# A two-layer transformer on one core: the norms' first products placed in the neighbouring blocks, their variances ahead of their spreads, earlier copies of the layer 0 sums, and rounded expert weights made by ScalarE

## The edit

Attention 0 gets four more products that centre X in place at its start; ScalarE copies them back. Its last DVE copy is split into halves; the products with the output weights run at its end, in its own PSUM banks: full rows for the first batch, 96 rows of OC and then the fresh OALL for the second. So the last four heads' rows go through no DMA. The norm after it adds the centred X while it copies to SBUF. The copies of OUT (it 0 to 6) stand three clamps earlier in VectorE's order. The norms n0m and n1m run inside the expert blocks, without a barrier before them; the adds of the experts' last sums wait each for their own group, and the loads for attention 1 are issued at the end of the experts' block. All norms take four variances, then four spreads. In the experts of layer 0, ScalarE in place of GpSimd rounds the weights of chunks 8 to 45, and VectorE in place of GpSimd makes the low part of the last group.

```diff
-def attention_l0(nc, X, shared, OC, kept, load_ahead):
+def attention_l0(nc, X, shared, OC, kept, load_ahead, consts, C, output, centred):
 
     NT = len(TILES0)
-    RING, LAG, VALUES = 3, 2, B
+    RING, LAG, VALUES = 3, 2, 2 * B
     STEPS = NT * HQ
     QP, KP, WV = shared.QP, shared.KP, shared.WV
     pack_loaded = shared.pack_loaded
...
-        ring = [pb(f"a0_ring{r}", S) for r in range(RING)]
+        ring = C + [pb("a0_ring2", S)]
...
                 keep(NIT - 2)
-                keep(NIT - 1)
...
+                def centre_input(b):
+
+                    if B + b >= RING:
+                        pe.wait_ge(ring_read, B + b - RING + 1)
+                    for half in range(2):
+                        at = b * S + half * GW
+                        last = nc.tensor.matmul(ring[(B + b) % RING][:, half * GW:(half + 1) * GW], consts["centre"][:], X[:, at:at + GW],
+                                                start=True, stop=True)
                     last.then_inc(ring_filled, 1)
 
...
+                            if it == NIT - 1 and T == NT - 1 and j == 0:
+                                pe.wait_ge(ring_read, step(NIT, 0, 0))
+                                output.centre_weights(pe, ring[2])
                             if half is not None and half <= (WIDTH0[T] - 1) // GW:
                                 weigh(it, T, half)
+                pe.wait_ge(output.weights_kept, 1)
+                for n in range(2):
+                    pe.wait_ge(kept[n], (NIT // 2 - n) * HQ * 16)
+                for g in range(NG):
+                    weights, outputs = output.first_term(g)
+                    last = nc.tensor.matmul(ring[g // 2][:, g % 2 * GW:(g % 2 + 1) * GW], weights, outputs,
+                                            start=True, stop=(g < NG // 2), skip_group_check=True)
+                    if g < NG // 2:
+                        last.then_inc(centred, 1)
+                for g in range(NG // 2, NG):
+                    pe.wait_ge(out_read, NIT + g - NG // 2)
+                    weights, outputs = output.last_term(OALL[:, (NIT - 1) % 2], g)
+                    nc.tensor.matmul(ring[g // 2][:, g % 2 * GW:(g % 2 + 1) * GW], weights, outputs,
+                                     start=False, stop=True, skip_group_check=True).then_inc(centred, 1)
...
+                for b in range(B):
+                    act.wait_ge(ring_filled, B + b + 1)
+                    nc.scalar.activation(X[:, b * S:(b + 1) * S], ring[(B + b) % RING][:], ACT.Copy).then_inc(ring_read, 1)
...
+                output.keep_weights(act, ring[2])
...
-                        if T == 1 and it:
-                            copy_out(it - 1)
-                copy_out(NIT - 1)
+                            if T == 1 and j == 0 and it:
+                                copy_out(it - 1)
+                for half in range(2):
+                    at = slice(half * GW, (half + 1) * GW)
+                    dve.wait_ge(pv_done, NIT * NT)
+                    dve.wait_ge(kept[(NIT - 1) % 2], (NIT - 1) // 2 * HQ * 16)
+                    nc.vector.tensor_copy(OALL[:, (NIT - 1) % 2, at], OUT[:, at]).then_inc(out_read, 1)
...
+    def centre(self, pe, g, Y):
+
+        self.nc.tensor.matmul(self.C[g][:], self.consts["centre"][:], Y[:, g * GW:(g + 1) * GW], start=True, stop=True)\
+            .then_inc(self.centred, 1)
+
+    def square(self, act, g):
+
+        act.wait_ge(self.centred, self.base + g + 1)
+        self.nc.scalar.activation(self.Q[g][:], self.C[g][:], ACT.Square).then_inc(self.squared, 1)
+
+    def keep(self, dve, g):
+
+        dve.wait_ge(self.squared, self.base + g + 1)
+        self.nc.vector.tensor_copy(self.CS[g][:], self.C[g][:]).then_inc(self.kept, 1)
+
+    def keep_with_input(self, dve, g):
+
+        dve.wait_ge(self.centred, self.base + g + 1)
+        self.nc.vector.tensor_tensor(self.CS[g][:], self.C[g][:], self.of_x(g), ALU.add).then_inc(self.kept, 1)
+
+    def square_kept(self, act, g):
+
+        act.wait_ge(self.kept, self.base + g + 1)
+        self.nc.scalar.activation(self.Q[g][:], self.CS[g][:], ACT.Square).then_inc(self.squared, 1)
+
+    def variance(self, pe, g):
+
+        pe.wait_ge(self.squared, self.base + g + 1)
+        for t in range(GW // P):
+            last = self.nc.tensor.matmul(self.S[g][:, t:t + 1], self.Q[g][:, t * P:(t + 1) * P], self.consts["mean_of"][:],
+                                         start=True, stop=True)
+        last.then_inc(self.variances, 1)
+
+    def deviation(self, act, g):
+
+        act.wait_ge(self.variances, self.base + g + 1)
+        self.nc.scalar.activation(self.dev_of[:, g], self.S[g][:, 0:GW // P], ACT.Sqrt, bias=self.consts["eps"][:]).then_inc(self.dev, 1)
...
+    def spread_inverse(self, pe, g):
+
+        pe.wait_ge(self.inv, self.base + g + 1)
+        for t in range(GW // P):
+            last = self.nc.tensor.matmul(self.S[g][:, t * P:(t + 1) * P], self.inv_of[:, g, t:t + 1].to_broadcast([P, P]),
+                                         self.consts["ident"][:], start=True, stop=True)
+        last.then_inc(self.spread, 1)
+
+    def rescale(self, dve, g):
+
+        dve.wait_ge(self.spread, self.base + g + 1)
+        dve.wait_ge(self.kept, self.base + g + 1)
+        self.nc.vector.tensor_tensor(self.of_x(g), self.CS[g][:], self.S[g][:], ALU.mult).then_inc(self.done, 1)
...
-                variance_of(0)
-                for g in range(1, NG):
-                    variance_of(g)
-                    spread_inverse(g - 1)
-                    if ahead is not None and g >= 2:
-                        ahead.logits_of(pe, g - 2, done, base + g - 1, C[g - 2])
-                spread_inverse(NG - 1)
+                        weights, outputs = update.final_term(g)
+                        nc.tensor.matmul(C[g][:], weights, outputs, start=False, stop=True, skip_group_check=True).then_inc(norm.centred, 1)
+                for g in range(NG):
+                    norm.variance(pe, g)
+                for g in range(NG):
+                    norm.spread_inverse(pe, g)
                 if ahead is not None:
-                    for g in range(NG - 2, NG):
-                        ahead.logits_of(pe, g, done, base + g + 1, C[g])
+                    for g in range(NG):
+                        ahead.logits_of(pe, g, norm, C[g])
...
+                for g in range(NG):
+                    if update is not None:
+                        norm.square(act, g)
+                    else:
+                        norm.square_kept(act, g)
+                for g in range(NG):
+                    norm.deviation(act, g)
...
-                for g in range(NG):
-                    dve.wait_ge(squared, base + g + 1)
-                    nc.vector.tensor_copy(CS[g][:], C[g][:]).then_inc(kept, 1)
-                invert(0)
-                for g in range(1, NG):
-                    invert(g)
-                    rescale(g - 1)
-                rescale(NG - 1)
-                dve.wait_ge(done, base + NG)
+                for g in range(NG):
+                    if update is not None:
+                        norm.keep(dve, g)
+                    else:
+                        norm.keep_with_input(dve, g)
+                for g in range(NG):
+                    norm.invert(dve, g)
+                for g in range(NG):
+                    norm.rescale(dve, g)
+                norm.finish(dve)
...
+    def first_term(self, g):
+
+        rows = slice(0, P if g < NG // 2 else (NQUAD - 1) * HQ * HD)
+        return self.centred_weights[rows, 0], self.OC[rows, g * GW:(g + 1) * GW]
+
+    def last_term(self, sums, g):
+
+        return self.centred_weights[:, 1], sums[:, (g - NG // 2) * GW:(g - NG // 2 + 1) * GW]
...
         raw, high, low = self.RAW[c % NRAW], self.WH[c % NSLOT], self.WL[c % NSLOT]
         pool.wait_ge(self.w_loaded[c % NRAW], (c // NRAW + 1) * 16)
-        if c >= NSLOT:
-            pool.wait_ge(self.down_done, (c - NSLOT + 1) * NG)
         self.nc.gpsimd.tensor_copy(high[:], raw[:]).then_inc(self.w_high, 1)
-        if c < NSLOT:
-            pool.wait_ge(self.w_high, c + 1)
-            self.nc.gpsimd.tensor_tensor(low[:], raw[:], high[:].bitcast(F32), ALU.subtract).then_inc(self.w_low_pool, 1)
+        pool.wait_ge(self.w_high, c + 1)
+        self.nc.gpsimd.tensor_tensor(low[:], raw[:], high[:].bitcast(F32), ALU.subtract).then_inc(self.w_low_pool, 1)
+
+    def split_high(self, act, c):
+
+        act.wait_ge(self.w_loaded[c % NRAW], (c // NRAW + 1) * 16)
+        act.wait_ge(self.down_done, (c - NSLOT + 1) * NG)
+        self.nc.scalar.activation(self.WH[c % NSLOT][:], self.RAW[c % NRAW][:], ACT.Copy).then_inc(self.w_rounded, 1)
 
     def split_low(self, dve, c):
 
         raw, high, low = self.RAW[c % NRAW], self.WH[c % NSLOT], self.WL[c % NSLOT]
-        dve.wait_ge(self.w_high, c + 1)
+        dve.wait_ge(self.w_rounded, c - NSLOT + 1)
...
-        return n % NG == 3
+        return n % NG == 3 and n < N - NG
...
```

(162 more changed lines are left out.)

62 lines of the change are left out of this document (19 added, 43 removed).

## The computation

```python
def _layernorm(x, axis=-1, eps=1e-05):
    m = jnp.mean(x, axis=axis, keepdims=True)
    v = jnp.var(x, axis=axis, keepdims=True)
    return (x - m) / jnp.sqrt(v + eps)
...
    def _L0_attn_ref(q, Wq, Wk, Wv, Wo, gamma):
...
        dist = jnp.maximum(q_norm - 2.0 * qk + jnp.swapaxes(k_norm, -2, -1), 0.0)
        scores = jnp.exp(-gamma[None, :, None, None] * SCALE * dist)
        mask = jnp.triu(jnp.ones((Sq, Sq), dtype=bool), k=1)
        scores = jnp.where(mask, scores, 0.0)
        out = jnp.einsum('bhst,bhtd->bhsd', scores, vh)
        out = out.transpose(0, 2, 1, 3).reshape(Bq, Sq, H * D)
        return out @ Wo
...
        def _mlp(x, gw, uw, dw):
            return jax.nn.silu(x @ gw.T) * (x @ uw.T) @ dw.T
...
        expert_out = jax.vmap(lambda gw_, uw_, dw_: _mlp(x, gw_, uw_, dw_))(Wg, Wu, Wd)
        routed = jnp.einsum('eth,te->th', expert_out, rw)
        shared = _mlp(x, Sg, Su, Sd)
        out = (routed + shared).reshape(B, S, H)
...
    x = _layernorm(x + _L0_attn_ref(x, ...), axis=-1)
    x = _layernorm(x + _L0_ffn_ref(x, ...), axis=-1)
    x = _layernorm(x + _L1_attn_ref(x, ...), axis=-1)
    x = _layernorm(x + _L1_ffn_ref(x, ...), axis=-1)
```

## Where the time went without the edit

| | |
|---|---|
| median of 3 runs | 1380.84 us (1368.17 to 1381.64) |
| profiled execution | 1376.67 us, span 1374.9 us |
| busy share, whole span | PE 93%, DVE 80%, ACT 65%, POOL 33% |
| 100 to 220 us (attention 0), busy us of 120 | PE 108.72, DVE 83.28, ACT 98.07, POOL 68.97, clock 0.86 |
| 300 to 480 us (experts 0), busy us of 180 | PE 175.57, DVE 170.12, ACT 97.09, POOL 48.36, clock 1.00 |
| 480 to 660 us (experts 0), busy us of 180 | PE 172.53, DVE 174.70, ACT 95.68, POOL 49.14, clock 1.00 |
| n1a: first product's copy starts, last group's rescale starts | 1127.7 us, 1136.6 us |
| n1m: last add of the experts starts, last rescale starts | 1359.28 us, 1371.35 us |

### Profiler output for the unedited kernel

One profiled execution on the slowest core, in us unless ns is written; L12 is line 12 of the kernel. 1 busy time (PEld: TensorE's weight loads), 2 busy tenths in 40 slices (PEclk: granted clock), 3 DMA queues, 4 the chain that ended last, 5 costly groups with the idle time before them and its releaser, 6 DMA issues. The chain is left out here.

```text
span 1374.9 us, 21195 instructions
## 1 busy us (share of the span) xinstructions
PE 1284.5 (93%) x7360; PEld 706.6 (51%) x7360; DVE 1098.6 (80%) x1752; ACT 897.4 (65%) x1506; POOL 448.0 (33%) x952
## 2 busy tenths in 40 slices
PE   5898998989999999999799999999999998999998
PEld 2222223767877777777432223322322246777776
DVE  5667674669999999999478888888888737688886
ACT  4878784335555555555264888888888856677775
POOL 4555554212222323322144224423432322312210
PEclk9888798999999999999898999999999999999999
DMA  5412111047666766663245645353333010121200
GB/s 158 130 44 76 45 41 34 6 96 173 156 155 153 161 154 148 162 152 92 104 132 124 137 133 143 91 129 93 97 94 91 26 33 31 63 92 47 92 31 31
DMA packets 70019, 135.86 MB, mean 99 GB/s; under 512 B 13031, under 2 KB 44328, under 8 KB 63112
## 3 DMA queue, kind: packets, MB, share of 16 engines
q1 hardware_dynamic: 68760, 133.46, 38.0%
q10 hardware_dynamic: 1152, 1.05, 0.2%
HBM read 116.87 MB, written 16.29 MB: 97 GB/s over the span
## 5 line engine op out<-in xcount | busy, mean ns | idle before, releaser
L1691 ACT ACTIVATE a_PR<-n1a_C 128x512 f32<-128x512 f32 x576 | 299.5, 602 | 80.8 <-PE n1a_C L1597 80.8
L1706 DVE CUSTOM_DVE_ANT_0 OC_last<-a_mring,a_COR 128x1024 bf16<-128x1024 f32 x256 | 302.7, 1219 | 43.9 <-PE a_mring L1564 43.6
L1534 POOL TENSOR_SCALAR_AFFINE_SELECT a_PR<-a_PR 128x128 f32<-128x128 f32 x512 | 136.2, 296 | 251.9 <-ACT a_PR L1691 251.3
L911 ACT ACTIVATE e_HH<-e_T 128x512 fp32r<-128x512 f32 x176 | 111.0, 633 | 157.6 <-DVE e_T L944 155.6
L1597 PE MATMUL n1a_C<-a_QP,a_KP 74*128 74x512 bf16 (+3 forms) x768 | 177.3, 334 | 5.0 <-ACT a_PR L1691 3.3
L402 ACT ACTIVATE a_PR<-a_ring,a_ng 128x1024 f32<-128x1024 f32 (+1 forms) x160 | 150.6, 1046 | 31.8 <-PE a_ring L345 31.8
L427 DVE TENSOR_SCALAR a_PR<-a_PR,a_lo,a_hi 128x1024 f32<-128x1024 f32 (+1 forms) x160 | 119.2, 763 | 61.7 <-ACT a_PR L402 61.3
L830 POOL TENSOR_TENSOR e_HL<-e_T,e_HH 128x512 fp32r<-128x512 f32 x44 | 68.4, 1554 | 272.8 <-ACT e_HH L911 268.5
L1616 PE MATMUL n1a_C<-a_PR,a_V 128*9 128x512 f32 (+3 forms) x1536 | 152.2, 492 | 0.0
L944 DVE TENSOR_TENSOR e_T<-e_T,e_ROUTE 128x512 f32<-128x512 f32 x176 | 143.5, 824 | 1.6 <-DMA e_ROUTE<-routing 1.6
L1597 PEld LDWEIGHTS n1a_C<-a_QP,a_KP 74*128 74x128 bf16 x768 | 57.1, 98 | 160.4 <-ACT a_PR L1691 119.3
(11 more groups left out here) (264 smaller groups left out, 2279.8 us busy)
## 6 DMA issues: line engine op xcount, KB each, us to landing
e_ROUTE<-routing SPq DMA_DIRECT2D x24, 704.0 KB
a_QP<-q_parts SPq DMA_DIRECT2D x72, 192.0 KB
e_RAW<-in_w_chunks SPq DMA_DIRECT2D x46, 192.0 KB, 3.8
a_QM<-q_parts SPq DMA_DIRECT2D x64, 128.0 KB, 2.8
e_GATE<-gates SPq DMA_DIRECT2D x8, 1024.0 KB, 4.6
e_ROUTE<-routing SPq DMA_DIRECT2D x8, 640.0 KB
a_KP<-k_parts SPq DMA_DIRECT2D x24, 192.0 KB
e_ROUTE<-routing SPq DMA_DIRECT2D x8, 576.0 KB
```

What stands on the lines that cost most here:

```text
L911: nc.scalar.activation(HH[n % NH][:], T[n % NTR][:], ACT.Copy).then_inc(high_done, 1)
L1534: last = nc.gpsimd.affine_select(out=d, in_=d, compare_op=keep, fill=0.0, base=0, pattern=[[step, P]], channel_multiplier=-step)
L1691: nc.scalar.activation(PR[:, g % NPR, j, :], ring[n % NRING][:], ACT.Exp).then_inc(s_read, 1)
L1706: nc.vector.tensor_tensor_reduce(out=junk[:, i % 2, :], in0=mring[k % 2][:], in1=COR[:, c:c + S], scale=1.0, scalar=-3.0e38, op0=ALU.mult, ...
```

## Measured

The kernel took 1333.62 us (median of 4 runs, 1330.79 to 1337.09) where the kernel before took 1376.24 us (median of 4).

| stage | before | after | difference |
|---|---|---|---|
| start of the trace to the first product of attention 0 | 30.7 | 31.4 | +0.8 |
| attention 0, to the start of the last copy of OUT | 191.7 | 167.5 | -24.2 |
| norm n0a, to the first product of the experts | 28.2 | 24.3 | -3.8 |
| experts of layer 0, to the end of their last product | 413.3 | 398.4 | -14.9 |
| norm n0m, to the first product of layer 1 | 18.2 | 15.1 | -3.1 |

The account below looks back on a forecast made before the run. Bound: TensorE inside the blocks (beside VectorE in layer 0's experts), and between them a chain through all engines, each norm behind a barrier. 9 - 4 + 6 + 7 + 5 + 2 + 5 = 30 us off 1380.8: about 1350 us, range 1337 to 1364.

Parts of the forecast that it names:

- the seven waits for the copy: Attention 0: TensorE waits 10.2 us for copies of OUT; copying three clamps earlier saves 6 us, part returning as ScalarE waits.
- The experts of layer 0: Experts' block of layer 0: rounding weights on ScalarE, busy 54% there, in place of GpSimd saves 5 us.
- TensorE's wait for the low parts of the weights: Experts of layer 0: TensorE waits 7.8 us for low weights; rounding on ScalarE removes this, within 5 us saved.
- a VectorE operation that a cast on GpSimd stretched: Experts of layer 0: a VectorE subtraction beside GpSimd's cast took 0.98 us, where most take 0.69.
- the way to a slower time: Experts of layer 0: ScalarE holds its silu waiting for a weight slot, 38 us lost, kernel about 1394 us; chance of slower 0.02.
- The norms: Between the blocks: shorter chains and fewer barriers save 9 us in n0a, 7 in n0m, 5 in n1m, 2 in n1a.
- The centring ahead of attention 0: Start of attention 0: four centring products stand on its path, about 4 us lost.

## Review

### Why the prediction was right in direction and too small in size

**The main cause.** The change made the kernel about 42.6 us faster, and the largest part came from moving seven copies of attention 0's sums (out of the PSUM tile that TensorE adds into next) three operations earlier on VectorE: TensorE no longer waits for them, and its clock stays up. That move alone, made in the kernel before, gave 1348.68 us against 1374.3 timed beside it; attention 0 went from 191.7 to 164.1 us. With the copies put back late, the changed kernel took 1354.65 us against 1333.62, and attention 0 went from 167.5 to 195.8 us.

**The step that failed.** The forecast sized this term by the seven waits for the copy, 10.2 us in all, and took 6 us of them as saved. The waits were right, and the size of the term was wrong: it measured 27.6 us. With each wait of about 1.46 us came 3 to 10 us at the lower of TensorE's two clock levels, 44 us in all, in which eight output products take 1.89 us and not 1.05. As an estimate, what runs there takes twice as long, so the loss is 17 us if the 10.2 us of waits all lie inside the 44, and 22 us if none does. When TensorE was given 84 needless products to do ahead of the late copies, the clock stayed at 1.00 and attention 0 took 173.3 us, 18.4 us less than without them. So some 17 to 18 us of the 27.6 are the clock and the rest is the wait. The forecast took TensorE's 108.72 busy us of 120 as the bound of this stage. The same row had the sign that it was not: a granted clock of 0.86 from 100 to 220 us. Busy time counts the slow products at their slow length, so it hides this loss.

On the clock, the Trainium skill, "TensorE: Matmul & The Clock Gate", Part 1, says that a gate sets the array's clock, 1.2 or 2.4 GHz, by how busy TensorE has been. In attention 0 the trace agrees, with 2 us windows at 0.50 behind the wait and 1.00 around it. Busy time as the profile shows it is not the whole of it, though: in norm n1a of the changed kernel the clock fell to 0.50 while TensorE was busy all of each 1 us window from 1086 to 1090 us.

**The experts of layer 0** were forecast at 5 us saved by rounding the weights on ScalarE, and gave 14.9 us. With the rounding back on GpSimd the changed kernel took 1343.73 us and the stage 408.8 us in place of 398.4, so the rounding is worth 10.4 us there. The forecast gave two reasons, TensorE's wait for the low parts of the weights and a VectorE operation that a cast on GpSimd stretched; both show in the traces, but the second was not priced. TensorE's wait for low weights fell from 8.0 us with the casts on GpSimd to 2.0 us (over 280 to 600 and 270 to 600 us). And VectorE's 176 weighing operations take 144.3 us beside GpSimd's casts and 134.1 us without them, 10.2 us less, on an engine that was busy 176 of 180 us (300 to 480 us) with the casts on either engine. That nearly is the gain, but no run separates the two reasons. ScalarE pays 0.51 us for each cast and has the room (busy 109.71 of the same 180 us); it did not hold up the experts, which had been named as the way to a slower time. Of the 4.5 us that are left, 1.7 came in a kernel with no change to the experts at all (411.6 us with only the copies moved), where the stage's first 10 us have a clock of 0.83 in place of 0.69 (1.00 in the changed kernel); the rest was not isolated.

The Trainium skill, "SBUF — State Buffer", on the two sides of SBUF, says that VectorE and GpSimd share one pair of ports, as an exclusive lock, when VectorE has two SBUF inputs and GpSimd reads SBUF, and that ScalarE has its own. The weighing reads two, and took 829 ns beside GpSimd's casts and 771 without them, which agrees.

**The norms** were forecast at 9, 7, 5 and 2 us saved, 23 in all; they gave 3.8 and 3.1 us in layer 0, and lost 0.8 and 3.2 us in layer 1, so about 3 us in all. The barriers, the DMA and the table load did leave the chain: n1m's first copy starts 0.6 us behind the start of the last add and not 3.2. But in all four norms of the changed kernel's profile the clock fell in the variances and spreads (mean 0.66 to 0.77; in the kernel before only in n0m, 0.79). Norm n1a, where only the order changed, took 12.8 us in place of 9.6. Putting the old order back returned n1a to 9.6 us, but left the kernel at 1331.12 us with n0a and n0m still slow; one profile with the new order had n0m and n1m at the full clock, 11.5 us each in place of 14.7; and one with the old order had n1a at 12.7 us and 0.73. So the clock falls in the norms under either order, and what makes it fall there is not settled. As an estimate (each norm's length times what its mean clock lacks of 1), the clock cost the four norms of the changed kernel 15 us and those of the kernel before 3, so some 12 of the 20 us that are missing. Part of the rest was counted too high: at the full clock, in the changed kernel with the rounding on GpSimd, n1m took 10.3 us from the start of the last add, 2.5 us less than before, where 5 had been forecast. Norm n0a was slow in all four profiles with the changed start, with either order (0.66, 0.66, 0.75, 0.75), where it was at 1.00 in the kernel before; there TensorE now idles 2.4 us behind the barrier, ahead of products of one column. That the gap is the reason was only argued.

**The centring ahead of attention 0** was forecast to cost 4 us. The stage with everything changed took 167.5 us and with the copy alone 164.1, 3.4 us more; with the copy late in both it took 195.8 us in the changed kernel and 191.7 in the kernel before, 4.1 us more. So the forecast was right, though no run has the centring alone.

**The sum.** The terms came to 30 us; measured were 42.6 us in the medians, 39.7 in the traces. Two terms were some 32 us too small and the norms some 20 us too large, so that the sum came as near as it did by luck. Of the remainder, attention 1 took 2.0 us more in the trace, for which nothing was forecast or tested.

### What to carry to other kernels

Price a wait of TensorE by what it does to the granted clock behind it, not by its own length: look at 2 us windows around each wait, and where the clock reads 0.50, count what runs there at twice its length. A stage that shows TensorE over 90% busy at a mean clock of 0.86 is not at its bound. Where an operation that frees a buffer can stand earlier in its engine's order at no cost, that is the cheapest repair; where it can't, even repeated work in the gap can pay, as the 84 products did. And count what a taken-away operation of GpSimd frees on VectorE, when VectorE is the full engine.

### What the runs showed of the hardware that was not expected

- With a wait of 1.47 us, behind two of 0.40 us, TensorE's granted clock halved for 3 to 10 us, at each of seven places. With the two of 0.40 us alone it stayed at 1.00, and so it did with one of 0.59 us in the place of the long one and the two ahead filled.
- A kernel with 84 more products on TensorE in attention 0 ran that stage 18.4 us faster.
- TensorE fell to the lower clock while it was busy without a gap: in n1a it was busy all of each 1 us window from 1086 to 1090 us, with products of one column, and the clock went from 1.00 to 0.50. The same instructions kept 1.00 in one profile and fell in another: n0m and n1m had 0.77 each in the changed kernel and 1.00 each in the one with the rounding on GpSimd, and n1a had 1.00 in the kernel before and 0.73 with the repeated products, which stand far ahead of it.
